# Three stages of a graph and mixture-of-experts kernel as one program per engine, without meetings between the stages

## The chip, the cores and the metric

The kernel runs on one core of a Trainium2 chip. A core has five engines with a program each: TensorE (PE; its weight loads are listed as PEld), VectorE (DVE), ScalarE (ACT), GpSimd (POOL) and SyncE (SP). They meet through semaphores. DMAs are issued by SyncE, ScalarE or GpSimd, from within their programs, and are carried by 16 DMA engines. The metric is the device time of one execution in microseconds. Before the change the median of three runs is 1347.26 us (1346.75 to 1348.27).

## The reference

A batch of 1250 nodes with 1024 features passes four residual steps; each first normalises every row (`_layernorm`).

```python
x = x + _L0_gnn_ref(ln(x))     # graph step: h = x W^T + b, summed over edges with 1/sqrt(deg) on both ends
x = x + _L0_ffn_ref(ln(x))     # 8 experts, top 2 of a softmax: gelu(x w1 + b1) w2 + b2, weighted
x = x + _L1_gnn_ref(ln(x))     # two layers h W_self + mean(h of neighbours) W_neigh + b, relu between
x = x + _L1_ffn_ref(ln(x))     # gated layer with weights in {-1, 0, 1} and rows in whole numbers up to 127
```

20000 edges (src, dst) are the same in both graph steps. What matters here is the second line: each node picks two of eight experts. The kernel gathers the normalised rows of an expert's nodes, works on them as a dense block, and brings each result row back to its node.

## The kernel before, in words

Nodes are cut into NT = 10 tiles of 128 rows. Products are made in 16-bit pieces: each operand is split into a high and a low half, and three products of halves make one. ScalarE makes the high half of an operand (`split`, `put`, `hi`), VectorE the low one.

The kernel has three functions, each of which opens a block (`nc.Block()`) with one program for each engine:

- `front` (line 137): counts the edges into a matrix (B0, and turned in B1), does the first graph step, and routes. Per tile VectorE computes the slots (`settle`), and GpSimd scatters the tile's normalised rows with two indirect DMAs (`send`, line 335) into `xs` in device memory, at 336 slots per expert (GROUP), counted by `sent[j % 6]`. At the end VectorE writes `passes_i`, the number of passes over the experts that the fullest expert needs, here one.
- `experts` (line 885): for each expert e, TensorE turns three chunks of 112 rows (`turn`, line 1101), does `first` (96 matmuls, line 1116) and, for each chunk, `second` (24 matmuls, line 1131); the turn of expert e + 1's chunk i stands ahead of `second(e, i)`. ScalarE copies the turned rows (`put`, line 1045), applies gelu (`hidden`, lines 1052 and 1054) and splits weights (line 1041); VectorE does the low halves (1160, 1164, 1169) and writes the result chunk into one of two buffers (`leave`, line 1178, counted by `y_out`). SyncE loads the first three chunks of rows, b1 and all weights (four stage buffers, each load waiting for `w_lo` of the load four before). GpSimd issues all other transfers: gathers of the next rows (`rows_in`, line 974), the biases (979), and the stores of result chunks to `results` (`store`, line 983, chunk m = 3e + i, counted by `stored[m % 2]`). At the end every engine reads `passes_i` (`value_load`) and branches past the code of further passes; GpSimd does so only when all stores have landed. ScalarE's program begins with a wait for b1 (`b1_in`).
- `tail` (line 1251): GpSimd fetches the two result rows of each node with indirect DMAs (`fetch`, line 1354, two per tile, four buffers), VectorE adds them (`merge`, line 1674) and takes the row statistics, GpSimd computes the root (line 127 and following), ScalarE norms (1429, 1435), VectorE takes the low half (1702), TensorE turns the tile (1529) and multiplies (`first`, line 1542). Ahead of that TensorE sums the degrees in a row product (line 1549), which waits for a memset of GpSimd (1349). Then follow the second graph step and the last layer.

Between the functions stands `end_phase` (lines 71 to 75):

```python
nc.clear_and_free_semaphores(held)
nc.all_engine_barrier()
held.clear()
```

## Time and profile before

| | us |
|---|---|
| median of three runs | 1347.26 |
| the profiled execution's own time | 1344.99 |
| its span, first to last instruction | 1343.2 |
| TensorE busy | 1230.9 (92%) |
| VectorE busy | 699.1 (52%) |
| ScalarE busy | 408.8 (30%) |
| GpSimd busy | 203.4 (15%) |

The page cuts the span into 40 slices of 33.6 us and gives the busy tenths of each engine and the granted clock of TensorE. TensorE shows 9 in nearly all of them; low ones stand at the start and the end, in slice 11 (1, at clock 5 of 10, where the front ends) and in slices 19 and 20 (6 and 6, where the experts end). In the rows below, a timeline row gives the start and the length of an instruction, its engine and line, and in brackets how long the engine sat idle before it and for whom. An engine's name with a q is its sequencer: there stand DMA issues, register loads, branches and drains. "To landing" is the time from a DMA's issue until its semaphore.

### The profile page before, as it was taken

Reading aid. Unit: us, or ns where it says so; the run is one execution under the profiler, and the core shown is the slowest. Engines: PE = TensorE matmul, PEld = TensorE weight load, DVE = VectorE, ACT = ScalarE, POOL = GpSimd, SP = SyncE. Lnnn points to the kernel's source line nnn. Section 1 sums busy time; section 2 is a strip of 40 time slices with the busy share of each in tenths; the row PEclk is TensorE's granted clock in tenths of the full one; section 3 lists DMA queues with packets and bytes.
Section 4 is the critical chain, followed back from the end, with each engine's and each line's share of the span. In section 5 each row is a group of like instructions: output and inputs, shape, how many; then the busy total and the mean of one; then the engine's idle time right before and its main releaser. Section 6 shows DMA issues by size and latency. Waiting matters only on the chain.

```text
span 1343.2 us, 18022 instructions
## 1 busy us (share of the span) xinstructions
PE 1230.9 (92%) x7234; PEld 645.2 (48%) x7234; DVE 699.1 (52%) x1319; ACT 408.8 (30%) x509; POOL 203.4 (15%) x362
## 2 busy tenths in 40 slices
PE   4999999898199999996699999999999999999994
PEld 1444444354166666664244455555544444444441
DVE  7988885777354555454666152322234425445343
ACT  4323333444154444442355212222122111111111
POOL 2110110134201111100633100000000021211210
PEclk9899999999589999999699999999999999999996
DMA  9500104133777777763653200312122200101001
GB/s 374 226 17 29 32 16 139 39 132 151 265 259 238 225 233 237 239 209 113 220 195 134 79 32 32 125 63 94 32 87 94 95 24 19 45 32 63 32 16 44
DMA packets 53082, 158.91 MB, mean 118 GB/s; under 512 B 6106, under 2 KB 6362, under 8 KB 52992
## 3 DMA queue, kind: packets, MB, share of 16 engines
q1 hardware_dynamic: 35616, 94.04, 20.0%
q0 software_dynamic: 15936, 58.40, 13.2%
q10 hardware_dynamic: 1440, 5.24, 1.0%
q8 instruction: 59, 0.97, 0.3%
q14 instruction: 31, 0.25, 0.1%
HBM read 109.55 MB, written 48.11 MB: 117 GB/s over the span
## 4 chain that ended last, share of the span: by engine, by line
PE 49%; DVE 1%; DMA 1%; ACT 0%; POOL 0%; issue 0%; DVEq 0%; POOLq 0%
PE ps_t L1542 8%; PE ps_t L1566 8%; PE ps_t L1584 8%; PE ps_t L1614 8%; PE ps_t L1576 6%; PE ps_t L1633 6%; PE ps_t L1653 3%; PE ps_t L1662 1%; PE ps_t L1529 1%; DMA BIG<-results,slot_i 1%; PE ps_t L1623 0%; DVE BIG L1768 0%; PE ps_t L1641 0%; POOL rstd L130 0%; DVE ffn_vmax L1803 0%
## 5 line engine op out<-in xcount | busy, mean ns | idle before, releaser
L1131 PE MATMUL ps_e<-BIG 128*112 128x512 f16 x576 | 128.0, 379 | 0.0
L494 PE MATMUL ps_l<-BIG 128*128 128x512 f16 x480 | 115.8, 394 | 1.1 <-DVE BIG L636 1.1
L1116 PE MATMUL ps_e<-BIG 128*128 128x336 f16 x768 | 113.0, 310 | 1.0 <-ACT BIG L1045 1.0
L1160 DVE SCALAR_TENSOR_TENSOR BIG<-BIG 128x1024 f16<-128x1024 f32 x68 | 82.3, 1223 | 57.0 <-ACT BIG L1041 56.8
L1542 PE MATMUL ps_t<-BIG 128*128 128x512 f16 x480 | 107.4, 385 | 1.2 <-issue 1.2
L1614 PE MATMUL ps_t<-BIG,X 128*128 128x512 f16 x480 | 105.2, 379 | 0.0
L1566 PE MATMUL ps_t<-BIG 128*128 128x512 f16 (+1 forms) x576 | 105.2, 344 | 0.0
L1584 PE MATMUL ps_t<-BIG,X 128*128 128x512 f16 x480 | 103.9, 379 | 0.0
L1131 PEld LDWEIGHTS ps_e<-BIG 128*112 128x112 f16 x576 | 73.4, 130 | 45.6
L536 PE MATMUL ps_l<-BIG 128*128 128x512 f16 x400 | 89.5, 384 | 5.6 <-DVE X L776 4.5
L1116 PEld LDWEIGHTS ps_e<-BIG 128*128 128x128 f16 x768 | 75.4, 99 | 38.6 <-issue 2.3
L1633 PE MATMUL ps_t<-BIG,B 128*128 128x512 f16 x400 | 88.0, 379 | 0.0
L1576 PE MATMUL ps_t<-B,X 128*128 128x512 f16 (+1 forms) x480 | 87.8, 344 | 0.0
L127 POOL TENSOR_SCALAR rstd<-mv 128x1 f32<-128x1 f32 x40 | 22.4, 560 | 400.3 <-DVE mv L122 400.2
L1566 PEld LDWEIGHTS ps_t<-BIG 128*128 128x128 f16 x576 | 56.4, 98 | 47.6
L494 PEld LDWEIGHTS ps_l<-BIG 128*128 128x128 f16 x480 | 45.2, 101 | 64.2 <-issue 17.7
L1542 PEld LDWEIGHTS ps_t<-BIG 128*128 128x128 f16 x480 | 47.0, 99 | 57.4 <-issue 3.0
L1614 PEld LDWEIGHTS ps_t<-BIG,X 128*128 128x128 f16 x480 | 46.9, 98 | 56.7
L1584 PEld LDWEIGHTS ps_t<-BIG,X 128*128 128x128 f16 x480 | 46.9, 98 | 56.3
L1041 ACT ACTIVATE BIG<-BIG 128x1024 f16<-128x1024 f32 x68 | 69.2, 1044 | 1.0 <-DMA BIG<-n 0.7
L1576 PEld LDWEIGHTS ps_t<-B,X 128*128 128x128 f16 x480 | 46.9, 98 | 39.6
L536 PEld LDWEIGHTS ps_l<-BIG 128*128 128x128 f16 x400 | 38.8, 99 | 52.8 <-DVE X L776 5.0
(226 smaller groups left out, 1636.9 us busy)
## 6 DMA issues: line engine op xcount, KB each, us to landing
BIG<-w SPq DMA_DIRECT2D x60, 512.0 KB, 4.5
xs<-BIG SPq DMA_DIRECT2D x3, 3584.0 KB, 31.8
results<-BIG POOLq DMA_DIRECT2D x24, 448.0 KB, 5.0
g_row<-xs POOLq DMA_DIRECT2D x21, 448.0 KB, 6.5
X<-x SPq DMA_DIRECT2D x18, 512.0 KB, 7.4
stage_t<-s SPq DMA_DIRECT2D x32, 256.0 KB, 3.2
rows<-BIG SPq DMA_DIRECT2D x10, 512.0 KB, 2.6
xres<-X ACTq DMA_DIRECT2D x10, 512.0 KB, 4.4
```

The costliest lines, as they stand in the source:

```text
L494: mm = pe.matmul(h_ps[:, h, :], xT[:, j % 2, a, k, :], w[:, k, b, h * HALF:(h + 1) * HALF], start=bool(first and (j or i % 3 == 0)), stop= ...
L536: return pe.matmul(sum_ps(2 * n + h), B0[:, m, n * P:(n + 1) * P], N[:, m, a, h * HALF:(h + 1) * HALF], start=(m == 0 and a == 0), stop=(m ...
L1041: act.activation(part, src, ACT.Copy, scale=WS).then_inc(w_hi, 1)
L1116: mm = pe.matmul(h_ps[m % 2], w1s[:, k, b, f * P:(f + 1) * P], xT[:, e % 2, a, k, :], start=(k == 0 and a + b == 0), stop=(k == KD - 1 and ...
L1131: mm = pe.matmul(y_ps(m)[:, h * HALF:(h + 1) * HALF], hT[:, a, k, i * UNIT:(i + 1) * UNIT], w2s[:, k, b, h * HALF:(h + 1) * HALF], start=( ...
L1160: dve.scalar_tensor_tensor(lo_, src, WS, hi_, ALU.mult, ALU.subtract).then_inc(w_lo, 1)
L1542: mm = pe.matmul(ps[:, 4 + 2 * (j % 2) + h, :], XT[:, k, a, j * P:(j + 1) * P], halves[:, h, k, b, :], start=(k == 0 and a + b == 0), stop ...
L1566: mm = pe.matmul(self_ps[:, c_:c_ + wd_], halves[:, 2 if i < 4 else 0, k, b, at], XT[:, k, a, c_:c_ + wd_], start=(k == 0 and a + b == 0), ...
L1576: mm = pe.matmul(agg_ps[:, c_:c_ + wd_], G0[:, j, a, i * P:(i + 1) * P], B1[:, j, c_:c_ + wd_], start=(j == 0 and a == 0), stop=(j == NT - ...
L1584: mm = pe.matmul(bank1(u), HT[:, j, a, k, :], halves[:, 1 + h, k, b, :], start=(k == 0 and a + b == 0), stop=(k == KD - 1 and a == 1))
L1614: mm = pe.matmul(ps[:, 2 + h, :], HT[:, n, a, k, :], halves[:, h, k, b, :], start=(k == 0 and a + b == 0), stop=(k == KD - 1 and a == 1))
L1633: mm = pe.matmul(ps[:, 4 + h, :], B1[:, m, n * P:(n + 1) * P], G1[:, m, a, h * HALF:(h + 1) * HALF], start=(m == 0 and a == 0), stop=(m == ...
```

## The change

Each function no longer opens a block. It records its five programs in an object (`Programs`), and one block at the end runs, on each engine, the programs of front, experts and tail one after the other. Both inner `end_phase` calls and both block ends go. What they ordered is ordered by waits:

- SyncE waits for the front's sums and the sixth tile's scatters (`sent[5]`), loads the four w2 pieces of expert 0, then waits for all scatters and for `passes_ok`, and loads rows, b1 and the other weights.
- The stores, the gathers of rows and the biases are issued by ScalarE, at places written into its program. ScalarE's wait for b1 stands ahead of `hidden(0, 0)`. The two bias buffers change places.
- GpSimd, after the first result chunk, clears the semaphores of the front while the experts run, and fills `lost`, which tells (`fresh`) the others to go on to their branches. The tail gets the numbers of these semaphores.
- GpSimd waits only for the stores up to chunk 22 ahead of its branch. The tail's first two fetches read `results` only up to that chunk; the last store is waited for ahead of the third fetch. Tile 0's nodes hold ranks below 128, so their slots of the last expert lie in its first two chunks.
- In the tail, SyncE, GpSimd and TensorE wait until experts' buffers are free (`h_lo`, `x_turned`, `y_out`). The degree row is summed in PSUM banks 2 to 4 instead of 5 to 7, and the second tile's turn waits for its copy (`row_out`).

The diff, with changes of indentation left out:

```diff
+class Programs:
+  def sync(self, program):
+    self.sp = program
...
 def gnn_ffn_kernel(nc, x, src, dst, l0_w, l0_b, gate, w1, b1, w2, b2, s0, n0, c0, s1, n1, c1, wg, wu, wd, out):
...
-    held = []
+    held, cleared = [], []
     def sem(name):
-      held.append(nc.alloc_semaphore(name))
+      held.append(nc.alloc_semaphore(name, num=cleared.pop(0)) if cleared else nc.alloc_semaphore(name))
       return held[-1]
...
-        with nc.Block() as block:
+        block = Programs()
         @block.sync
...
           dve.wait_ge(passes_ok, 5)
-          dve.tensor_copy(passes_i[:, :], most[:, :])
-    front()
-    end_phase()
+          dve.tensor_copy(passes_i[:, :], most[:, :]).then_inc(passes_ok, 1)
+      block.summed, block.sent, block.passes_ok = summed, sent, passes_ok
+      block.first, block.last = e_in.num, held[-1].num
+      assert [h.num for h in held] == list(range(block.first, block.last + 1))
+      return block
-    def experts():
+    def experts(front_):
...
         g_row = sb("g_row", [P, 3, 2 * D], F16, c)
-        b2b = [BIG[:, 58496:60544].bitcast(F32), sb("b2b", [P, D], F32, c)[:, :]]
+        b2b = [sb("b2b", [P, D], F32, c)[:, :], BIG[:, 58496:60544].bitcast(F32)]
         h32 = sb("h32", [P, 2, GROUP], F32, c)
...
         moved = sem("moe_moved")
-        arrived, go = sem("moe_arrived"), sem("moe_go")
+        arrived, go, through, fresh = sem("moe_arrived"), sem("moe_go"), sem("moe_through"), sem("moe_fresh")
...
-        with nc.Block() as block:
+        block = Programs()
         @block.sync
         def _(sp):
-          def weights(q0):
-            for q in range(q0, 72):
+          def weights(q0, some):
+            for q in some:
               e, i = q // 8, q % 8
...
+          sp.wait_ge(front_.summed, 2 * NT)
+          sp.wait_ge(front_.sent[5], 32)
+          weights(4, range(4, 8))
+          for r in range(MR):
+            sp.wait_ge(front_.sent[r], 32 * ((NT - 1 - r) // MR + 1))
+          sp.wait_ge(front_.passes_ok, 6)
           rows_in()
           sp.dma_start(b1T[:, :, :], b1).then_inc(b1_in, 16)
-          weights(4)
+          weights(4, range(8, 72))
+          sp.wait_ge(fresh, 1)
           passes = sp.value_load(passes_i[0:1, 0:1], min_val=1, max_val=4)
...
               sp.sem_inc(arrived, 1)
-              sp.wait_ge(go, 1)
-              sp.sem_inc(arrived, 1)
+              sp.wait_ge(go, p)
+              sp.sem_inc(through, 1)
               rows_in()
-              weights(0)
+              weights(0, range(72))
...
         def _(pool):
-          def rows_in(e, i):
-            pool.wait_ge(x_turned, 3 * e - 2 + i)
-            pool.dma_start(g_row[0:UNIT, i, :].bitcast(F32), xs[e * GROUP + i * UNIT:e * GROUP + (i + 1) * UNIT, :]).then_inc(g_in[i], 16)
-          def bias(e):
-            if e >= 2:
-              pool.wait_ge(y_out, 3 * e - 3)
-            pool.dma_start(b2b[e % 2], b2[e:e + 1, :].broadcast_to([P, D])).then_inc(b2_in[e % 2], 16)
-          def store(m):
-            pool.wait_ge(y_out, m + 1)
-            pool.dma_start(results[m * UNIT:(m + 1) * UNIT, :], y32[0:UNIT, m % 2, :]).then_inc(stored[m % 2], 16)
+          pool.wait_ge(y_out, 1)
+          pool.dma_reset(range(front_.first, front_.last + 1))
+          pool.sem_clear(range(front_.first, front_.last + 1))
+          pool.memset(lost[:, :, :], 0.0).then_inc(fresh, 1)
-          def move():
-            bias(0)
-            bias(1)
-            for i in range(3):
-              rows_in(1, i)
-            for e in range(8):
-              for i in range(3):
-                if e + 2 < 8:
-                  rows_in(e + 2, i)
-                store(3 * e + i)
-              if e + 2 < 8:
-                bias(e + 2)
-            for s in range(2):
-              pool.wait_ge(stored[s], 16 * 12)
-          move()
+          pool.wait_ge(stored[0], 16 * 12)
+          pool.wait_ge(stored[1], 16 * 11)
           passes = pool.value_load(passes_i[0:1, 0:1], min_val=1, max_val=4)
...
               pool.wait_ge(arrived, 4)
+              pool.wait_ge(stored[1], 16 * 12)
               for s in g_in:
...
                 pool.sem_clear(s)
-              pool.sem_inc(go, 1)
-              pool.wait_ge(arrived, 8)
-              pool.sem_clear(go)
               pool.sem_clear(arrived)
-              move()
+              pool.sem_inc(go, 1)
+              for s in range(2):
+                pool.wait_ge(stored[s], 16 * 12)
...
+          def rows_in(e, i):
+            if 1 <= e < 8:
+              act.dma_start(g_row[0:UNIT, i, :].bitcast(F32), xs[e * GROUP + i * UNIT:e * GROUP + (i + 1) * UNIT, :]).then_inc(g_in[i], 16)
+          def bias(e):
+            act.dma_start(b2b[e % 2], b2[e:e + 1, :].broadcast_to([P, D])).then_inc(b2_in[e % 2], 16)
+          def store(m):
+            act.wait_ge(y_out, m + 1)
+            act.dma_start(results[m * UNIT:(m + 1) * UNIT, :], y32[0:UNIT, m % 2, :]).then_inc(stored[m % 2], 16)
           def work(q0):
...
               put(0, i)
+              if i == 0:
+                bias(0)
+                bias(1)
+              rows_in(1, i)
             for q in range(4, 8):
...
               s = 8 * e + 8
+              if e == 0 and q0 == 4:
+                act.wait_ge(b1_in, 16)
               hidden(e, 0)
+              if e:
+                store(3 * e - 1)
+                if e < 7:
+                  bias(e + 1)
               split(s, q0)
...
                   put(e + 1, i)
+                  rows_in(e + 2, i)
                 split(s + 4 + i, q0)
+                if i:
+                  store(3 * e + i - 1)
               split(s + 7, q0)
+            store(23)
-          act.wait_ge(b1_in, 16)
           work(4)
+          act.wait_ge(fresh, 1)
           passes = act.value_load(passes_i[0:1, 0:1], min_val=1, max_val=4)
...
           work(4)
+          pe.wait_ge(fresh, 1)
           passes = pe.value_load(passes_i[0:1, 0:1], min_val=1, max_val=4)
...
           work(4)
+          dve.wait_ge(fresh, 1)
           passes = dve.value_load(passes_i[0:1, 0:1], min_val=1, max_val=4)
...
               dve.scalar_tensor_tensor(weight[:, :, :].rearrange("p i j -> p j i"), rank[:, :, :], 0.0, lost[:, :, :], ALU.is_ge, ALU.mult).then_inc(idx_ok, 1)
-              dve.wait_ge(go, 1)
-              dve.sem_inc(arrived, 1)
+              dve.wait_ge(go, p)
+              dve.sem_inc(through, 1)
               work(0)
+      block.x_turned, block.h_lo, block.y_out, block.stored = x_turned, h_lo, y_out, stored
+      return block
-    def tail():
+    def tail(experts_):
...
-        row_ps = flat[:, 5 * HALF:5 * HALF + NP]
+        row_ps = flat[:, 2 * HALF:2 * HALF + NP]
         self_ps = flat[:, 0:NP]
...
-        with nc.Block() as block:
+        block = Programs()
         @block.sync
         def _(sp):
+          sp.wait_ge(experts_.h_lo, 32)
           sp.dma_start(c0T[:, :], c0).then_inc(c0_in, 16)
+          sp.wait_ge(experts_.x_turned, 24)
+          sp.wait_ge(experts_.y_out, 21)
           for n in range(48):
...
         def _(pool):
+          pool.wait_ge(experts_.h_lo, 32)
           pool.memset(ones16[:, :], 1.0).then_inc(ones_ok, 1)
...
               pool.wait_ge(added, i - 3)
-            pool.indirect_dma_start(fetched[:, i % 4, :], None, results[:, :],
+            if i == 2:
+              pool.wait_ge(experts_.stored[1], 16 * 12)
+            reach = 7 * GROUP + 2 * UNIT if i < 2 else 8 * GROUP
+            pool.indirect_dma_start(fetched[:, i % 4, :], None, results[0:reach, :],
                         bass.IndirectOffsetOnAxis(ap=slot_i[:, i % 2, i // 2:i // 2 + 1], axis=0)).then_inc(fetched_in[i % 4], 16)
...
             pe.wait_ge(lo_ok, j + 1)
+            if j == 1:
+              pe.wait_ge(row_out, 1)
             for a, free in ((0, put_hi), (1, put_lo)):
...
           pe.wait_ge(ones_ok, 1)
+          pe.wait_ge(experts_.y_out, 23)
           for m in range(NT):
...
               moments_of(dve, n, n, stats2, moments2, o)
+      return block
...
-    experts()
-    end_phase()
+    first = front()
+    middle = experts(first)
+    for h in held[:first.last - first.first + 1]:
+      nc.release_semaphore(h)
+      cleared.append(h.num)
+    del held[:len(cleared)]
     degree_row = sb("degree_row", [P, NP], F32)
-    tail()
+    last = tail(middle)
+    while cleared:
+      sem(f"left{cleared[0]}")
+    with nc.Block() as block:
+      @block.sync
+      def _(sp):
+        first.sp(sp)
+        middle.sp(sp)
+        last.sp(sp)
...
     end_phase()
```

## Rows read from the trace of the kernel before

**Rows 1.** Windows view: stretch, busy us by engine, granted clock, DMA share, GB/s.

```profile
384.00:628.00 244.00, 243.71 (x1631) 160.46 (x1628) 129.50 (x139) 108.77 (x145) 24.74 (x47) 1.00 0.70 221
...
700.00:1300.00 600.00, 600.00 (x3102) 295.03 (x3101) 231.53 (x305) 126.35 (x154) 66.24 (x109) 1.00 0.18 64
```

**Rows 2.** Timeline, TensorE after the front: start us, us; in brackets, idle before.

```profile
361.77 1.68 PE L1101 MATMUL ps_e<-ident,g_row 112*128 112x112 f16 x16 [14.52 <-DMA g_row<-xs]
...
374.51 9.70 PE L1116 MATMUL ps_e<-BIG 128*128 128x336 f16 x51 [1.01 <-ACT BIG L1045]
```

**Rows 3.** Timeline of GpSimd, SyncE, VectorE and ScalarE around the same seam.

```profile
350.44 0.95 POOL L335 DMA_INDIRECT xs<-BIG,place_i  x1 [0.30 <-issue]
...
358.01 1.26 SPq L956 DMA_DIRECT2D g_row<-xs  x3
...
363.49 0.62 DVE L1164 COPY BIG<-ps_e 128x896 f16<-128x896 f16 x1 [13.54 <-PE ps_e L1101]
...
368.04 0.92 ACT L1045 ACTIVATE BIG<-ps_e 128x896 f16<-128x896 f16 x1 [23.43 <-DMA b1T<-b]
```

**Rows 4.** The front's block end (line 237) on GpSimd: duration ns, start us.

```profile
L237 POOLq COMPARE_BRANCH  x1: 38/38/38, 354.8 to 354.8; - x1
```

**Rows 5.** Windows view around the seam: columns as in rows 1.

```profile
339.00:354.00 15.00, 1.86 (x28) 1.31 (x26) 9.08 (x58) 2.19 (x7) 7.61 (x8) 0.50 0.72 286
375.00:379.00 4.00, 4.00 (x16) 2.15 (x15) 3.57 (x4) 3.98 (x5) 0.00 (x0) 0.50 0.78 228
```

**Rows 6.** Timeline, one handover between experts, and a DMA issue on ScalarE's queue.

```profile
403.39 0.92 ACT L1045 ACTIVATE BIG<-ps_e 128x896 f16<-128x896 f16 x1 [4.11 <-PE ps_e L1101]
...
412.05 0.54 ACT L1052 ACTIVATE h<-ps_e,b1T 128x336 f32<-128x336 f32 x1 [5.86 <-PE ps_e L1116]
...
406.43 1.22 DVE L1178 SCALAR_TENSOR_TENSOR BIG<-ps_e,BIG 112x1024 f32<-112x1024 f32 x1
...
408.43 13.84 PE L1116 MATMUL ps_e<-BIG 128*128 128x336 f16 x96
...
654.65 0.35 ACTq L1430 DMA_DIRECT2D xres<-X  x1
```

**Rows 7.** Timeline between the experts and the tail: TensorE, VectorE, GpSimd.

```profile
612.01 15.70 PE L1131 MATMUL ps_e<-BIG 128*112 128x512 f16 x72
...
622.57 1.23 DVE L1178 SCALAR_TENSOR_TENSOR BIG<-ps_e,b2b 112x1024 f32<-112x1024 f32 x1 [1.69 <-PE ps_e L1131]
...
639.38 0.20 POOL L1349 MEMSET ones<- 128x128 f16 x1 [9.60 <-POOLq L74]
640.12 1.03 POOL L1354 DMA_INDIRECT BIG<-results,slot_i  x1 [0.53 <-issue]
...
646.64 1.28 DVE L1674 SCALAR_TENSOR_TENSOR X<-BIG,weight,X 128x1024 f32<-128x1024 f32 x1 [5.39 <-DMA BIG<-results,slot_i]
...
650.99 2.63 DVE L1674 SCALAR_TENSOR_TENSOR X<-BIG,weight,X 128x1024 f32<-128x1024 f32 x2
...
657.00 1.23 DVE L1702 TENSOR_TENSOR BIG<-BIG 128x1024 f16<-128x1024 f32 x1 [1.81 <-ACT BIG L1435]
...
661.39 7.53 PE L1542 MATMUL ps_t<-BIG 128*128 128x512 f16 x24 [1.22 <-issue]
```

**Rows 8.** Sequencers at the expert block's end: lines 1001, 1215, 937, duration ns, start us.

```profile
L1001 POOLq TENSOR_LOAD <-passes_i x1: 509/509/509, 632.7 to 632.7; - x1
...
L937 DVEq DRAIN  x1: 60/60/60, 631.3 to 631.3; - x1
L937 POOLq DRAIN  x1: 4463/4463/4463, 634.0 to 634.0; - x1
...
L1215 DVEq COMPARE_BRANCH  x1: 69/69/69, 628.4 to 628.4; - x1
```

**Rows 9.** DMA: stores of results from 618 to 640, and all fetches by slot_i.

```profile
results<-BIG POOLq DMA_DIRECT2D x3, 448.0 KB, 3.5
...
DMA to landing us min/median/max: 4.6/6.6/8.3
```

More of the change, by code:

```diff
@@ L876, in _ @@
[L876 to L885 removed]
+                                dve.tensor_copy(total[:, 0, :], sel[:, 0, :]).then_inc(sel_ok, 1)
@@ L1036, in _ @@
[L1036 to L1047 removed]
+                @block.scalar
@@ new lines, in work @@
+                    def work(q0):
+                        for i in range(3):
+                            turn(0, i)
+                        for e in range(8):
+                            first(e, q0)
+                            for i in range(3):
+                                if e + 1 < 8:
+                                    turn(e + 1, i)
+                                second(e, i, q0)
+                    work(4)
+                    pe.wait_ge(fresh, 1)
+                    passes = pe.value_load(passes_i[0:1, 0:1], min_val=1, max_val=4)
```

2474 lines of the change are left out of this document (1245 added, 1229 removed).

## The prediction

> **What bounds the kernel now.** I read the stretches of the windows view first: through the expert stage TensorE is busy for 243.71 of 244.00 us at granted clock 1.00 [rows 1], so nothing that only frees another engine there can shorten it. Time can only come out of the seams, the places where one block of programs ends, semaphores are cleared, all engines meet and the next block starts. The timeline of TensorE shows two. Seam A, routing to experts: the first transposes of the experts run at 361.77 after 14.52 us of waiting for gathered rows, and the first expert matmul at 374.51 [rows 2]. Seam B, experts to the second graph stage: the last expert matmul ends at 612.01 + 15.70 = 627.7 and the first dense matmul of the tail runs at 661.39 [rows 7], 33.7 us in which TensorE does only the degree-row product and some transposes. From there TensorE is full again, 600.00 of the 600 us from 700 to 1300 [rows 1], so what is gained at the start of that run is gained at the end. The front is untouched but for the last semaphore increment.
>
> **Seam A, what is removed.** GpSimd's last scatter into xs is issued at 350.44; GpSimd stands at its branch out of the block at 354.8, so by then all scatters have landed; SyncE issues the first gather of rows only at 358.01 [rows 3, 4]. The 3.2 us between are the drain, the meeting of the engines, the clearing and a second meeting. In the new program SyncE itself waits for the scatters' semaphores and issues at once: 3.2 us. The number of passes, which it also waits for, is computed beside the scatters.
>
> The second part is the wait for b1. ScalarE's first copy of turned rows, put(0,0), starts at 368.04, after 23.43 us that end with the DMA of b1T; VectorE's twin of that copy, released by the same transposes, started at 363.49 [rows 3]. The change moves that wait behind the three puts and four splits, to the first use of b1: 368.04 - 363.49 = 4.55 us. It isn't late there: b1T follows the rows on SyncE's queue as before, landing at worst 10 us after their issue (358.01 to 368.04), so near 366; the three puts alone run till 368. ScalarE now also issues the two biases and the first rows of expert 1 between those puts. An issue on its queue takes 0.35 us and stands beside a running activation in the trace [rows 6]; three are 1.05 us, and the interval between put and next put holds a transpose group of some 1.7 us anyway [rows 2]. I take 0.
>
> **Seam A, what is added.** Four loads of w2 (512 KB each, 2.1 MB) start as soon as the sixth tile's scatters have landed, near 339. Until 354 the DMA engines are busy with share 0.72 at 286 GB/s, so they have 15 x 0.28 = 4.2 us left, and full share is 286/0.72 = 397 GB/s [rows 5]. The loads need 2.1 MB/397 GB/s = 5.3 us; 1.1 us doesn't fit and delays the last scatter. Bounds: 0 (the loads take only gaps, and the queue behind 358 is emptier, which I don't count) and 5.3 (all of it ahead of the last scatter). I take 1.1, since the gaps are real and lie early in the stretch. Seam A: 3.2 + 4.55 - 1.1 = 6.65 us, from 2.5 to 7.75.
>
> The Trainium skill ("DMA: Bandwidth & Descriptors", section "Issuing engines are not separate DMA queues") says that transfers started by different engines share the same 16 engines and interleave. It speaks against this prefetch: by it the loads cut into the scatters from the start, and the price would be nearer its upper bound, which makes the sum 13.7 instead of 17.9; rival C below has that chance.
>
> **Experts.** GpSimd's stores, gathers and biases (53 DMAs) move to ScalarE's queue, in the order of its program, and a store must wait for VectorE's y_out. Look at one expert [rows 6]: put(e+1,2) at 403.39, 0.92 us long, two splits behind it, the last over by 406.19; then ScalarE waits 5.86 us until 412.05. VectorE writes the second chunk (leave) 406.43 to 407.65. In the new order the second split comes behind the store, so it runs near 408 to 409 instead of till 406.2. VectorE's split follows at 409 to 410.2 and its third leave until 411.4: all ahead of ScalarE's next duty at 412.05, and TensorE needs that split's weights only in the second matmuls, some 14 us after 408.43. Ahead of TensorE's own start at 408.43 stand only the split and put before the store, whose order doesn't change. The delay of 2.6 us per expert falls into 5.86 us of idle time: cost 0. If the cover were gone, each us beyond it costs up to 7 times, for seven handovers. GpSimd's clearing of the front's semaphores runs while it has nothing else to do: 0. The same holds for SyncE, which waits for nothing here.
>
> **Seam B.** Before, GpSimd reads the number of passes from 632.7 (the last store has landed), stands at its drain at 634.0, is held in it for 4463 ns, and after the two meetings issues the first indirect fetch at 640.12 [rows 7, 8]. Now that fetch needs only chunks up to the 23rd. VectorE writes it at 622.57 + 1.23 = 623.8; ScalarE issues the store at 623.9; these stores land in 3.5 us [rows 9]: 627.4. Reading the passes and branching takes GpSimd 632.7 to 634.0, 1.3 us: 628.7. In the old tail the memset and the register work ahead of the fetch took 0.74 us (639.38 to 640.12): 629.4. I add 0.5 for GpSimd's first indirect DMA in 280 us, an estimate with bounds 0 and 4.5 (the whole old drain reappearing as a hold of the next instruction). So the fetch starts at 629.9 instead of 640.12: 10.2 us. Its data took 646.64 - 640.12 = 6.5 us; these fetches land in 4.6 to 8.3 us, 6.6 the median [rows 9]. SyncE's four loads of tail weights, which ran beside it, now go out before 620; I take 1.0 us off, bounds 0 and 1.9. Seam B: 11.2 us, from 5.7 to 12.6.
>
> What is late next? From the merge at 646.64 to the first matmul at 661.39 the chain is merge, statistics, GpSimd's root, norm, split, transposes, copies: 14.75 us, unchanged. Tile 1's fetches now wait for the last store: VectorE's last leave follows TensorE's end at 627.7 by one leave, 1.23 us: 629.0. The store lands at 632.6, fetch 3 is issued behind fetch 2 (1.03 us and a short gap) at 633.9 and lands at 640.5 by the median; VectorE wants it at 650.99 - 11.2 = 639.8. The 0.7 us fall into the 1.81 us for which VectorE waits at 657.00 [rows 7]; only at 8.3 us would 0.6 us come through. The degree row moves to banks 2 to 4, and tile 1's transposes must wait for it; it starts near 629 when TensorE is free, ends before 639, and those transposes come after the first matmuls near 650: 0.
>
> **Sum.** 6.65 + 11.2 = 17.85 us off. The profiled span of 1343.2 becomes 1325.3; its execution took 1344.99, 1.79 us more than the span, so 1327.1. The median of the three runs is 1347.26, 2.27 above the profiled one, and the forecast goes with the median: 1347.26 - 17.85 = **1329.4 us**.
>
> **Rivals.**
> B, the hold on GpSimd stays. Its drains took 4463 ns at seam B with nothing queued, so something in that engine may need the time whatever instruction comes. Against it: the drain is gone, and with no DMA issued from GpSimd in the experts there is nothing for it to drain. Gain 17.85 - 4.0 = 13.9: 1333.4. The Trainium skill ("Runtime: NRT & Kernel Launch", section "Instruction fetch mechanics") says that a taken branch to a target outside the prefetched pages waits for a fetch of instructions. Here VectorE's branch is at 628.4 and its drain at 631.3, 2.8 us, which agrees, while GpSimd's took under 0.5 us [rows 8]; by the rule applied to GpSimd the fetch would start 2.3 us later, 1331.7, inside this rival.
> C, the w2 prefetch delays the last scatter by its full 5.3 us: gain 13.65, 1333.6.
> D, TensorE's clock comes back early at seam A. It is granted 0.50 from 375 to 379 [rows 5], after 13 us with little work, so 4 us of matmuls cost twice their time. Now the transposes follow one another closely ahead of them; if that lifts the clock before the first matmul, 2 us more come back (and up to 0.65 in the transposes): 1327.
> E, slower: ScalarE's in-order stores. It must wait for VectorE's leave, which waits for ScalarE's split of the same group; if issuing 448 KB stores from ScalarE held its program for more than the free 5.86 - 2.6 = 3.3 us, TensorE would stall at each handover. It decides from 3.3 + 17.85/7 = 5.85 us of added hold per expert; at 7 us of hold the time is 1347.26 - 17.85 + 7 x 3.7 = 1355. For it: 53 DMAs in a program that had none here. Against: 0.35 us per issue.
> F, it does nothing: the seams close only if no other wait takes over within 0.2 us of each; two independent ones can't both be masked, by the rows above.
>
> **Chances.** Forecast within 2.5 us 0.50, B 0.15, C 0.10, D 0.18, E 0.04, F 0.03. Together B and C would give 1337. Range 1323 to 1336. A measurement of this kernel tells 0.2% (2.7 us) from no change; faster by more 0.93, within 0.03, slower 0.04.
>
> **What would show it.** Right: the gather of expert 0's rows issued within 0.3 us of the last scatter's landing; ScalarE's first put within 0.2 us of VectorE's; TensorE without gaps from the first expert matmul, 253 us long as before; the first indirect fetch 2 us after TensorE's last expert matmul, before 12.4 us after it; first dense matmul about 22 us after it instead of 33.7. Wrong: gaps on TensorE at the start of an expert's first matmuls, a GpSimd instruction held for 4 us after its branch, or the scatters landing after 357.

## The result, and the profile after

The median of four runs is 1328.99 us (1328.65 to 1329.84), beside 1347.01 us (1346.50 to 1348.27) for the kernel before on the same chip: ratio 0.9873, 95% interval 0.9860 to 0.9886. The profiled execution took 1328.65 us, its span is 1326.8 us.

The page after, its first lines and one row of part 6 (to landing at the end):

```profile
span 1326.8 us, 17982 instructions
...
PE 1227.7 (93%) x7234; PEld 644.4 (49%) x7234; DVE 698.8 (53%) x1319; ACT 410.0 (31%) x509; POOL 174.6 (13%) x310
...
results<-BIG ACTq DMA_DIRECT2D x24, 448.0 KB, 4.2
```

TensorE's busy time fell by 3.2 us (1230.9 to 1227.7), and the rest of the 16.4 us between the two spans (1343.2 and 1326.8 us) is time in which it waited. The stores show as issued from ScalarE's queue.

The timeline around seam A, five engines; it answers to [rows 2, 3]:

```profile
340.30 2.08 SPq L973 DMA_DIRECT2D BIG<-w  x4
...
358.32 1.27 SPq L977 DMA_DIRECT2D g_row<-xs  x3
...
350.84 0.95 POOL L355 DMA_INDIRECT xs<-BIG,place_i  x1 [0.30 <-issue]
...
361.92 1.67 PE L1133 MATMUL ps_e<-ident,g_row 112*128 112x112 f16 x16 [14.27 <-DMA g_row<-xs]
...
370.10 16.77 PE L1148 MATMUL ps_e<-BIG 128*128 128x336 f16 x96 [1.01 <-ACT BIG L1051]
...
363.63 0.62 DVE L1197 COPY BIG<-ps_e 128x896 f16<-128x896 f16 x1 [13.29 <-PE ps_e L1133]
...
363.63 0.92 ACT L1051 ACTIVATE BIG<-ps_e 128x896 f16<-128x896 f16 x1 [18.63 <-PE ps_e L1133]
```

SyncE's first gather stands 358.32 - 350.84 = 7.48 us after GpSimd's last scatter; before it was 7.57. ScalarE's put starts with VectorE's copy, at 363.63, and no longer waits for b1T. The first expert matmul comes 8.18 us after the first transposes, before 12.74.

The timeline around seam B; it answers to [rows 7]:

```profile
608.26 15.70 PE L1163 MATMUL ps_e<-BIG 128*112 128x512 f16 x72
...
624.00 1.23 DVE L1211 SCALAR_TENSOR_TENSOR BIG<-ps_e,BIG 112x1024 f32<-112x1024 f32 x1 [1.25 <-PE ps_e L1163]
...
625.26 0.31 ACTq L1072 DMA_DIRECT2D results<-BIG  x1
...
624.78 0.20 POOL L1389 MEMSET ones<- 128x128 f16 x1 [229.56 <-issue]
...
625.51 1.01 POOL L1397 DMA_INDIRECT BIG<-results,slot_i  x1 [0.53 <-issue]
...
630.00 0.94 POOL L1397 DMA_INDIRECT BIG<-results,slot_i  x1 [2.21 <-DMA results<-BIG]
...
631.48 2.68 DVE L1720 SCALAR_TENSOR_TENSOR X<-BIG,weight,X 128x1024 f32<-128x1024 f32 x2 [3.06 <-DMA BIG<-results,slot_i]
...
646.04 6.86 PE L1587 MATMUL ps_t<-BIG 128*128 128x512 f16 x24 [1.22 <-issue]
```

TensorE ends the experts at 608.26 + 15.70 = 623.96. GpSimd's first fetch follows at 625.51, the first dense matmul at 646.04.

To see where the gain sits I cut both profiled executions at the same instructions:

| us | before | after | gain |
|---|---|---|---|
| front, to the issue of the last scatter | 350.44 | 350.84 | -0.40 |
| seam A, to the first expert matmul | 24.07 | 19.26 | 4.81 |
| of it: to the first gather | 7.57 | 7.48 | 0.09 |
| of it: to the first transposes | 3.76 | 3.60 | 0.16 |
| of it: to the first expert matmul | 12.74 | 8.18 | 4.56 |
| experts, to TensorE's end | 253.20 | 253.86 | -0.66 |
| seam B, to the first dense matmul | 33.68 | 22.08 | 11.60 |
| of it: to the first fetch | 12.41 | 1.55 | 10.86 |
| of it: to the first merge | 6.52 | 5.97 | 0.55 |
| of it: to the first dense matmul | 14.75 | 14.56 | 0.19 |
| rest | 681.81 | 680.76 | 1.05 |
| span | 1343.2 | 1326.8 | 16.4 |

By the medians the gain is 18.0 us. The profiled execution before took 1344.99, 2.0 below its median, and the one after 0.3 below its own; that is the difference. The interval of the ratio allows 15.4 to 18.9.

Three stretches in the windows view of after, the two around the rise of the clock and the experts at full clock (PE, PEld, DVE, ACT, POOL busy; granted clock; DMA share; GB/s):

```profile
374.00:376.00 2.00, 2.00 (x9) 1.07 (x8) 1.66 (x2) 0.00 (x0) 0.00 (x0) 0.50 0.89 248
...
376.00:378.00 2.00, 2.00 (x15) 1.38 (x14) 0.00 (x0) 1.29 (x2) 0.00 (x0) 0.98 0.83 307
...
384.00:623.50 239.50, 239.50 (x1604) 157.75 (x1602) 126.89 (x136) 107.79 (x142) 0.12 (x1) 1.00 0.70 226
```

And the clock's rise in the kernel before:

```profile
376.00:378.00 2.00, 2.00 (x9) 1.10 (x8) 2.00 (x3) 2.00 (x3) 0.00 (x0) 0.50 0.66 193
...
378.00:380.00 2.00, 2.00 (x12) 1.18 (x10) 2.00 (x2) 1.52 (x2) 0.00 (x0) 0.72 0.81 278
```

From 384 to the experts' end TensorE has no gap, as before [rows 1]. Its clock, after some 12 us with little work, is granted 0.50 at the first expert matmuls in both kernels. In the kernel before it rose 4.6 us into them (374.51, full from about 379), in the changed one 5.9 us into them (370.10, full from 376.0): 1.3 us more at half speed, which costs half of that. This is the 0.66 of the experts. Why the rise comes later is not shown; in after_again it comes near 375.5, 5.8 us after the first matmul at 369.71. At seam B it went the other way: 4.5 us of dense matmuls at 0.50 in the kernel before (661.39 to near 666), 3.0 in the changed one (646.04 to near 649), which gives 0.7 of the 1.05 of the rest.

### The profile page after: what moved, and what is told of

Same layout as the page of the kernel before. It is cut to its first block, busy times and chain, and to the rows that moved or that the text cites. A ratio compares the mean times of both kernels' runs of the same rounds, so it can differ in the third digit from the quotient of the medians.

```text
span 1326.8 us, 17982 instructions
## 1 busy us (share of the span) xinstructions
PE 1227.7 (93%) x7234; PEld 644.4 (49%) x7234; DVE 698.8 (53%) x1319; ACT 410.0 (31%) x509; POOL 174.6 (13%) x310
## 4 chain that ended last, share of the span: by engine, by line
PE 69%; DMA 2%; DVE 1%; ACT 1%; issue 0%; POOL 0%; POOLq 0%; DVEq 0%; SPq 0%
PE ps_e L1163 9%; PE ps_e L1148 9%; PE ps_t L1587 8%; PE ps_t L1612 8%; PE ps_t L1630 8%; PE ps_t L1660 8%; PE ps_t L1622 7%; PE ps_t L1679 7%; PE ps_t L1699 3%; PE ps_e L1133 2%; PE ps_t L1708 1%; PE ps_t L1574 1%; DMA xs<-BIG,place_i 1%; DMA BIG<-results,slot_i 0%; PE ps_t L1669 0%
```

## Seam A: the loads of w2 ate what the meetings gave

The scatters' time to landing, in the DMA view of 339 to 356, before:

```profile
xs<-BIG,place_i POOLq DMA_INDIRECT x8, 3.5
```

and after:

```profile
BIG<-w SPq DMA_DIRECT2D x4, 512.0 KB, 7.4
...
xs<-BIG,place_i POOLq DMA_INDIRECT x8, 7.3
```

The meetings are gone, but the scatters land 7.3 us after their issue, the last one too (4.1 before). SyncE does issue when they land: 350.84 + 7.3 = 358.1, and the gather is at 358.32. The theory is rival C's mechanism: the four loads of w2 (512 KB each) share the DMA engines with the scatters, whose share from 342 to 358 is 0.99. Its rival is that the queues' change of issuer or some hold at the start of the block costs the same. Two kernels differ from after in the loads alone, one in the wait for b1.

**after_again**: the changed kernel itself, beside the three others.

> The changed kernel once more, as the base for the others of this chip. Expected 1329.0 us, within 0.5.

Measured: 1328.79 us (1328.09 to 1330.24), ratio 0.9872 (0.9855 to 0.9888), seam A 19.27, experts 253.87, seam B 22.24. These three segments repeat within 0.2 us between the two executions. Over all the versions below that leave seam B alone it lies between 21.9 and 23.0 us, so a difference of less than 1.1 us there says nothing by itself.

**w2_behind_rows**: all eight loads behind the rows and b1, as before the change.

```diff
-                    weights(4, range(4, 8))
                     for r in range(MR):
...
-                    weights(4, range(8, 72))
+                    weights(4, range(4, 72))
```

> SyncE loads expert 0's four w2 pieces behind its gathers and b1 instead of ahead of the wait for the scatters. In the changed kernel the last scatter, issued at 350.84, lands 7.29 us later, at 358.13; before the change it landed within 4.4 us of its issue. Theory (bytes): the four loads fill the DMA engines and push the last scatter back by 2.9 us; without them it lands 4.4 us after issue, the gathers go out near 355.3, and the time falls by 2.9 us to 1326.1 (1325.5 to 1326.7). Rival (something of the new wait itself, the order of SyncE's waits or the meeting that is gone, makes the landing late): no change, 1329.0. Third: w2 comes too late for the second matmuls of expert 0 and the gain is lost again, with a gap of TensorE near 384.

Measured: 1326.93 us (1325.98 to 1328.24), ratio 0.9857 (0.9841 to 0.9874). The timeline of SyncE and TensorE:

```profile
354.08 1.26 SPq L977 DMA_DIRECT2D g_row<-xs  x3
...
379.39 3.59 PE L1147 MATMUL ps_e<-BIG 128*128 128x336 f16 x24 [0.79 <-ACT h L1057]
```

The last scatter was issued at 349.72, so the gather follows it by 4.36 us where after has 7.48: the loads cost 3.1 us. Seam A is 16.10. The price of having no prefetch is small: TensorE waits 0.79 us for an h of ScalarE, since the weights arrive late and three of ScalarE's splits wait for them (`DMA BIG<-w`, 0.76, 2.30 and 0.30 us). The scatters answer the rival too: without the loads, with the same waits and no meeting, the last one lands 4.1 us after its issue, as in the kernel before.

**w2_half** and **w2_half_again**, one kernel on two chips: two loads ahead of the rows, two behind.

```diff
-                    weights(4, range(4, 8))
+                    weights(4, range(4, 6))
...
-                    weights(4, range(8, 72))
+                    weights(4, range(6, 72))
```

> Only two of the four w2 pieces are loaded ahead of the wait for the scatters, the other two behind the gathers. Theory (gaps): the DMA engines have some 3.2 us of gaps between 342 and 354 in the kernel before, and two pieces need about that (four took 6.5 us), so the last scatter lands nearly as without any: within 0.6 us of the run with all four behind the rows, 1326.4. Rival (each load slows the scatters that it is interleaved with, gaps or not): half of the 2.9 us, 1327.5.

> w2_half once more, as the base for the two fills: 1327.5 us, within 1.0; last scatter's issue to first expert matmul 16.7 us, seam B 22.3 us.

Measured: 1327.98 us (1326.05 to 1329.38), ratio 0.9857 (0.9841 to 0.9874), and 1326.62 us (1323.31 to 1330.30), ratio 0.9867 (0.9844 to 0.9890). SyncE's queue in the first:

```profile
341.03 0.81 SPq L973 DMA_DIRECT2D BIG<-w  x2
...
356.37 1.27 SPq L977 DMA_DIRECT2D g_row<-xs  x3
```

The last scatter was issued at 351.63: the gather follows by 4.74 us (4.72 in the second), 0.4 more than without any load, and TensorE has no gap at all. So two loads fit into the gaps of the scatters and four don't. The idea of gaps was right and their size wrong. The four loads were issued at 340.3, their data moves from about 342, so of the stretch from 339 [rows 5] the first 3 us, with their gaps, didn't count. The windows view of before from 342 to 354, and SyncE's queue (its share of 17 us) in the DMA view of after from 339 to 356:

```profile
342.00:354.00 12.00, 0.58 (x5) 0.38 (x5) 6.68 (x45) 0.58 (x3) 5.71 (x6) 0.50 0.76 306
```

```profile
q1 hardware_dynamic: 576, 2.10, 36.1%
```

So 0.24 x 12 = 2.9 us are free where 4.2 were counted, and the four loads (2.10 MB) take 0.361 x 17 = 6.1 us of all the DMA engines where 5.3 were counted. What doesn't fit is 3.2 us, and 3.1 were measured. Two loads need 3.1 us, about what is free.

**b1_wait_first**: ScalarE's wait for b1 back at the start of its program.

```diff
+                    act.wait_ge(b1_in, 16)
                     work(4)
```

> ScalarE's wait for b1 is put back at the head of its expert program; all else as changed. Theory: b1 now lands 5.3 us after its issue at 359.6, near 364.9, since no w2 loads and no biases run beside it, and the first put could start at 363.63; the cost is 1.3 us, 1330.3. Rival: the forecast's term of 4.55 us is what the wait costs by itself, 1333.5.

Measured: 1333.09 us (1330.61 to 1334.12), ratio 0.9896 (0.9879 to 0.9914). VectorE and ScalarE:

```profile
364.79 0.62 DVE L1196 COPY BIG<-ps_e 128x896 f16<-128x896 f16 x1 [13.35 <-PE ps_e L1132]
...
366.18 0.92 ACT L1051 ACTIVATE BIG<-ps_e 128x896 f16<-128x896 f16 x1 [20.08 <-DMA b1T<-b]
```

The wait costs 366.18 - 364.79 = 1.39 us here, and seam A is 1.46 longer than after's. It cost 4.55 before. The gain of 4.56 thus has two causes: the moved wait, and b1T landing 5.3 to 5.5 us after its issue where it took 8.7 before, with GpSimd's two biases (issued at 358.54 and 359.13) and four loads of w2 issued beside it. Two other runs tell these apart. With the loads of w2 behind b1T but the biases later it took 5.9 (w2_behind_rows). With the loads ahead of the rows but the biases issued by GpSimd beside the rows again (gpsimd_issues, below) it took 10.4, in the DMA view of 340 to 370:

```profile
b1T<-b SPq DMA_DIRECT2D x1, 16.0 KB, 10.4
```

So it is the biases, which the change moved behind the first put. The stretch from the first transposes to the first expert matmul is 12.74 us in the kernel before, 9.57 with the biases moved and the wait in its old place (b1_wait_first), 9.08 with the wait moved and the biases in their old place (gpsimd_issues), and 8.18 with both. Either step alone gives 3.2 to 3.7 of the 4.56. The median is 4.3 us above after_again, of which the seam explains 1.5. The profiled execution has 1.5 more in the front, which lies ahead of the wait, and 1.9 more in the rest. That stays open.

**seam_a_met**: a meeting put back at seam A alone, with the loads behind the rows.

```diff
+        with nc.Block() as block:      # front on each engine
+            ...
+        nc.all_engine_barrier()
         with nc.Block() as block:      # experts, then tail
```

> As w2_behind_rows (w2 loads behind the gathers), but the front is a block of its own again, with the meeting of all engines at its end and one more; semaphores are still cleared while the experts run. Theory: the meetings alone cost what lay between the last scatter's landing and the gather before the change: gather 7.5 us after the last scatter's issue instead of 4.36, seam A 19.2 us (last scatter's issue to first expert matmul) against 16.1, time 1326.9 + 3.1 = 1330.0. Rival (the clearing of the semaphores was most of it): the gather comes within 1 us of 4.4.

Measured: 1331.33 us (1329.24 to 1332.21), ratio 0.9886 (0.9869 to 0.9902). GpSimd's drain at the block end put back (duration ns, start us), and TensorE:

```profile
L1867 POOLq DRAIN  x1: 1702/1702/1702, 355.5 to 355.5; - x1
```

```profile
384.59 3.59 PE L1147 MATMUL ps_e<-BIG 128*128 128x336 f16 x24 [2.67 <-ACT h L1057]
```

The gather comes 7.04 us after the last scatter, 4.36 without the meeting (w2_behind_rows): it costs 2.7 us, where 3.2 was read for the meetings and the clearing between them [rows 3, 4]. Of these 2.7, 1.7 are GpSimd's drain. The rival, that the clearing was most of it, is wrong: with the meeting and no clearing there the gather is still 2.7 us late. TensorE then loses 2.67 us at an h of ScalarE (experts 255.54), where w2_behind_rows lost 0.79. The loads stand at the same place, 10.0 us before the first expert matmul in both; here the last of the four lands 14.1 us after its issue and is split at 375.36, 5.5 us after that matmul, there it lands after 12.1 and is split 3.5 after it. So having no prefetch costs 0.8 in one execution and 2.7 in another, and with two loads ahead TensorE had no gap in either execution.

## Seam B: as computed, by another account of the drain

**seam_b_met**: a meeting at seam B alone; GpSimd issues no DMA in the experts, as in after.

```diff
         with nc.Block() as block:      # front, then experts
+            ...
+        nc.all_engine_barrier()
+        with nc.Block() as block:      # tail
```

> The changed kernel with the tail as a block of its own: all engines meet twice between experts and tail, but no engine waits for the last store to land before, and GpSimd has issued no DMA in the experts. Theory: the meeting ends when VectorE is past its branch, near 628, and the first fetch goes out near 629.5, 4 us later than without: seam B (last expert matmul to first dense one) 26.1 us against 22.1, time 1333.0; the 4.46 us drain of GpSimd of the kernel before does not come back. Rival 1: it comes back but ends beside VectorE's way, near 629: 1334. Rival 2 (the meeting itself was nearly all of the 11.6 us): seam B over 31 us, 1339 or more.

Measured: 1334.44 us (1333.10 to 1336.94), ratio 0.9915 (0.9898 to 0.9931). The drains at the block end put back:

```profile
L1868 POOLq DRAIN  x1: 126/126/126, 624.2 to 624.2; - x1
...
L1868 DVEq DRAIN  x1: 66/66/66, 627.0 to 627.0; - x1
...
L1868 ACTq DRAIN  x1: 80/80/80, 629.0 to 629.0; - x1
```

GpSimd's drain takes 126 ns, not the 4463 of before [rows 8], and ScalarE, which now has issued the same 53 DMAs, drains in 80 ns. The drain at the end of the kernel shows that the DMAs issued by GpSimd make the difference: in after and in gpsimd_issues (below) GpSimd issues the same 32 DMAs in the tail, and in the second 47 more in the experts, behind the clearing of the semaphores. In after:

```profile
L1868 POOLq DRAIN  x1: 3767/3767/3767, 1300.8 to 1300.8; - x1
```

In gpsimd_issues:

```profile
L1871 POOLq DRAIN  x1: 7519/7519/7519, 1305.0 to 1305.0; - x1
```

The second takes 3752 ns longer, 80 ns for each of the 47, although they had landed more than 650 us before; the 4463 ns are 84 for each of 53. So it is not that the last store had only just landed. The drain with which the clearing of the semaphores begins is an exception (207 ns at 394.2 in after, with 20 scatters before it), and why is open.

The first fetch still comes 6.96 us after TensorE's end, 5.4 later than in after: now ScalarE ends the meeting at 629.0. Its last store is issued at 624.70 (its landing isn't waited for), then it reads the number of passes and branches over the code of further passes. The branches of VectorE and ScalarE:

```profile
L1249 DVEq COMPARE_BRANCH  x1: 69/69/69, 624.1 to 624.1; - x1
...
L1114 ACTq COMPARE_BRANCH  x1: 50/50/50, 625.8 to 625.8; - x1
```

VectorE's drain stands at 627.0 and ScalarE's at 629.0, 2.9 and 3.2 us after the branch, GpSimd's 0.5 us after its own at 623.7. Seam B is 28.78, 6.7 more than after's: 5.4 for the fetch, and 1.3 because the fetches' data comes later, with SyncE's first loads of the tail issued beside them (630.08 to 631.44). So of the 11.60 us gained, 6.7 come back with the meeting alone, where 4 was expected; the rest, 4.9, is what the short drain and the dropped wait for the last store give beside a meeting.

**gpsimd_issues**: no meeting, but stores, gathers and biases go back to GpSimd.

```diff
+                    move(False)      # GpSimd: bias, rows_in and store as before the change
...
-                                    rows_in(e + 2, i)      # and ScalarE's other issues
```

> The changed kernel, but GpSimd issues stores, gathers and biases again in the order that they had before the change; ScalarE issues none in the experts. GpSimd must now issue the last store ahead of its branch, so its first fetch is 2.5 us later. Theory: seam B 24.6 us against 22.1, experts as long as with ScalarE's issues (253.9), time 1331.5. Rival 1 (GpSimd is held for 4 us once it has DMAs to wind up): 1335.5. Rival 2 (ScalarE's issues cost the experts the 0.66 us that they are longer by): experts 253.2.

Measured: 1333.58 us (1329.33 to 1333.77), ratio 0.9896 (0.9878 to 0.9914). GpSimd:

```profile
627.40 0.52 POOL L1011 DMA_DIRECT2D results<-BIG  x1 [4.66 <-DVE BIG L1214]
...
629.56 1.03 POOL L1400 DMA_INDIRECT BIG<-results,slot_i  x1 [0.54 <-issue]
```

GpSimd issues the last store at 627.40 itself, and the first fetch follows only 3.71 us after TensorE's end (2.2 more than after). No hold of 4 us comes in the place of the drain. From its issue to the first merge it takes 4.45 us where after has 5.97, but VectorE then waits 0.75 us for the second fetch's data, so only 0.9 of the 2.2 us comes back, and seam B is 23.35, 1.3 more, just outside the spread of the versions that leave it alone. The experts take 253.92 (after 253.86), with no gap on TensorE in either: ScalarE's issues cost nothing. Seam A's last part is 0.9 longer (9.08), as the third chunk of rows, with the biases issued beside it, lands 9.0 us after its issue (after: 5.5). The median lies 4.6 us above after's, more than the 2.0 us of the two seams; front and rest have 2.8 in the profiled execution, without a cause that I can name.

**fetch_after_all**: the first fetch waits for the last store too.

```diff
-                        if i == 2:
+                        if i == 0:
                             pool.wait_ge(experts_.stored[1], 16 * 12)
```

> The changed kernel, but the tail's first fetch waits for the last store too (the wait stands ahead of fetch 0 instead of fetch 2). The last store lands near 630.0, the first fetch went out at 625.51. Theory: all 4.5 us come through, seam B 26.6 us, time 1333.3. Rival (tile 1 and GpSimd's roots set the start anyway): under 1.5 us.

Measured: 1332.42 us (1331.94 to 1334.25), ratio 0.9896 (0.9880 to 0.9913). GpSimd:

```profile
629.98 1.01 POOL L1397 DMA_INDIRECT BIG<-results,slot_i  x1 [5.09 <-DMA results<-BIG]
```

The fetch is 6.05 us after TensorE's end (after: 1.55), and seam B is 25.75: 3.7 more. That is what the early fetch gives. Of its 4.5 us 0.8 is paid for by the landing: beside the last store the first fetch takes 5.97 us to the merge instead of 4.45, but behind it the second merge waits 0.81 us for its data, so that the statistics of the tile come 7.9 us after the first fetch here and 8.7 in after.

## The clock, and ScalarE's spare time

**fill_a** and **fill_ab**: w2_half with matmuls without use ahead of the seam's work, 36 in TensorE's wait at seam A, in the second also 42 behind the degree row.

```diff
+                    for _ in range(36):
+                        pe.matmul(ps[:, 6, :], ident[:, :], B1[:, 0, 0:HALF], start=True, stop=True)
                     work(4)
```

> w2_half, and TensorE does 36 matmuls of 512 columns on constants into a free bank while it would wait for expert 0's rows (347.9 to 360.1). The computed outputs don't change. Theory: the clock is 0.50 until 4 to 6 us into the first expert's matmuls because TensorE stood idle before; with the fill it is 1.00 from the first transpose on. Three transpose groups shorten from 1.65 to 0.95 us and 4.5 to 6 us of matmuls to half: 2.1 + 2.6 = 4.7 us less, 1322.9. Rival 1: the gaps between the three transposes bring the low clock back, only 2 us or less gained. Rival 2: the fill runs into the rows' arrival and delays the first transpose by 1 to 2 us.

> fill_a, and 42 more such matmuls behind the degree-row product, while TensorE waits for tile 0 of the tail (631 to 642.9). Theory: clock 1.00 at the first dense matmuls: the first transposes 1.89 to 1.06 us, 3 us of matmuls at half speed to 1.5: seam B 21.4 us against 22.3, and 1.5 us less behind it: 2.3 us together, 1320.6. Rival: the clock falls again in the 3 us between fill and first transpose, no gain over fill_a.

Measured: 1327.86 us (1325.59 to 1329.60), ratio 0.9866 (0.9845 to 0.9886), and 1328.06 us (1327.14 to 1331.11), ratio 0.9875 (0.9854 to 0.9896). TensorE in fill_a, and its clock in the windows view:

```profile
347.55 10.26 PE L1178 MATMUL ps_e<-B,ident 128*128 128x512 f16 x36
...
360.80 0.96 PE L1133 MATMUL ps_e<-ident,g_row 112*128 112x112 f16 x16 [3.00 <-DMA g_row<-xs]
```

```profile
357.00:362.00 5.00, 1.76 (x20) 0.99 (x18) 0.20 (x1) 0.20 (x1) 0.00 (x0) 1.00 0.73 223
...
362.00:366.00 4.00, 2.04 (x21) 1.86 (x22) 1.05 (x2) 1.63 (x2) 0.00 (x0) 0.57 1.01 355
...
366.00:372.00 6.00, 4.99 (x28) 3.09 (x26) 3.43 (x4) 4.70 (x5) 0.00 (x0) 0.50 1.05 317
...
372.00:376.00 4.00, 4.00 (x27) 2.62 (x26) 1.82 (x2) 1.82 (x2) 0.00 (x0) 0.90 1.03 279
```

The filling works as far as it goes: the first transposes run at clock 1.00 and take 0.96 us instead of 1.67. But TensorE stood idle for 3.0 us between the filling and the transposes, and then for 1.1 us behind each group, for a copy. The clock falls at about 362.6, in the first of these gaps of 1.1 us, and the first expert matmuls (368.27) run at 0.50 again until near 372.8. Whether the idle 3.0 us or the gaps bring it down is not separated here. The scatters also landed 1.7 us later (the gather at +6.40), for which I have no cause. Seam A is 17.40 (w2_half 16.46 and 16.69): no gain. At seam B, in fill_ab, the first transposes take 1.07 us instead of 1.89, after 2.95 us of idleness, and the clock is 0.51 again from 642 to 644 and 0.50 until near 648.9; seam B is 21.78 us (fill_a 22.09), within what it varies by, and the medians show no gain.

**scalar_hold**: ScalarE repeats the last split of each handover four times ahead of it, 4.32 us of added work behind the store; it tests rival E by its price.

```diff
+                                for r in range(4):
+                                    act.activation(part_, src_, ACT.Copy, scale=WS).then_inc(hold, 1)
+                                    act.wait_ge(hold, 4 * e + r + 1)
                             split(s + 7, q0)
```

> The changed kernel with four extra activations per expert (1.05 us each, done one after the other, on the same data with the same result) ahead of the split that stands behind the second store: ScalarE's program is held some 4.5 us longer at each of seven handovers. In the changed kernel's trace ScalarE still idles 2.96 us before the next expert's first gelu, and TensorE needs that gelu only for its third group, 3.4 us later. Theory (the handover has 6.4 us to spare, not 3.3): TensorE doesn't stall, experts 253.9 to 255, time within 1 us of 1329. Rival (the forecast's reckoning, in which a hold over 3.3 us stalls TensorE one for one): 7 x 1.2 = 8.4 us or more, 1337.

Measured: 1331.75 us (1330.91 to 1333.82), ratio 0.9891 (0.9875 to 0.9908). The handover in after, without the hold (it answers to [rows 6]), and with it:

```profile
404.28 1.06 ACT L1047 ACTIVATE BIG<-BIG 128x1024 f16<-128x1024 f32 x1 [2.78 <-DVE BIG L1211]
...
408.30 0.54 ACT L1058 ACTIVATE h<-ps_e,b1T 128x336 f32<-128x336 f32 x1 [2.96 <-PE ps_e L1148]
...
404.68 5.58 PE L1148 MATMUL ps_e<-BIG 128*128 128x336 f16 x38
...
411.72 0.54 ACT L1058 ACTIVATE h<-ps_e,b1T 128x336 f32<-128x336 f32 x1
```

```profile
404.61 4.32 ACT L1113 ACTIVATE BIG<-BIG 128x1024 f16<-128x1024 f32 x4 [2.78 <-DVE BIG L1218]
...
415.19 0.52 ACT L1059 ACTIVATE h<-ps_e,b1T 128x336 f32<-128x336 f32 x1
...
415.77 3.59 PE L1155 MATMUL ps_e<-BIG 128*128 128x336 f16 x24 [0.34 <-ACT h L1059]
```

In after the split behind the store waits 2.78 us for VectorE's leave and ScalarE's idle time ahead of the gelu falls from 5.86 to 2.96 us, 2.9 against the 2.6 computed; TensorE goes from one expert to the next without a gap. With 4.32 us on top TensorE loses 0.34 us at six handovers, 2.0 us in all (experts 255.70, 1.8 more). So some 4.0 us more would have been free at each handover, neither the 3.3 of the forecast's reckoning nor the 6.4 of this run's own theory. TensorE doesn't wait for the first gelu but for the second, ahead of its last 24 matmuls. That gelu stands at 411.72 in after, 7.0 us after the expert's first matmul (404.68), and here at 415.19, 10.2 us after it (405.01): 3.1 us later, of which 1.8 come between the two gelus, where ScalarE waits 2.32 us at its third store for VectorE's leave, itself held up by the late split.

## Why the prediction was right

The forecast was 1329.4 us and the median is 1328.99. That it is so close is partly chance: in the profiled executions the steps give 16.4 us, not 17.85 (seam A -1.84, seam B +0.40, experts -0.66, front -0.40, rest +1.05), and the execution before was a low one. By its own steps:

- **Seam A, meetings 3.2 less prefetch 1.1.** The step that was mis-sized. Removed 2.7 (seam_a_met) to 3.3 (the last scatter's landing to the gather: 3.5 before, 0.2 after), given back 3.1 (w2_behind_rows); net 0.09 instead of 2.1. The failure is in "so they have 15 x 0.28 = 4.2 us left" and "The loads need 2.1 MB/397 GB/s = 5.3 us": the gaps were counted from 339, before any load could use them, so that 2.9 us were free, and the loads took 6.1. A delay of 1.1 was forecast and 3.1 came. The bounds (0 to 5.3) held it. One of the prediction's own signs of being wrong, the scatters landing after 357, did show: the last landed at 358.1. Of rival C the mechanism was right, with three fifths of its size. The Trainium skill ("DMA: Bandwidth & Descriptors", section "Issuing engines are not separate DMA queues") says that transfers of different issuers share the DMA engines and interleave; the trace agrees (time to landing 3.5 to 7.3 us), though two of the four loads cost only 0.4 us.
- **Seam A, b1: 4.55.** Measured 4.56, but its cause was given in half. The prediction gave all of it to the moved wait, which alone brings 3.7 (gpsimd_issues); that the biases moved too makes b1T land earlier, which alone brings 3.2 (b1_wait_first), and the two overlap. The term came out all the same because it was read from VectorE's copy, which doesn't depend on what holds up b1T; with the biases left in their place it would have been 3.7.
- **Experts: 0.** TensorE has no gap, and neither the issues (gpsimd_issues) nor the order (2.9 of 5.86 us) cost anything. The clock took 0.66, for which there was no term.
- **Seam B, 11.2.** Measured 11.60: the fetch 10.86 earlier (10.2 forecast, with 0.5 added for GpSimd's first indirect DMA, of which nothing is seen), the landing 0.55 shorter (1.0), the chain from merge to matmul 14.56 for 14.75. The third fetch is issued at 630.00, when the last store has landed, and delays nothing.
- **Rival B** (a hold stays on GpSimd) is false: register load at 623.4 and memset at 624.78, no instruction held. The Trainium skill ("Runtime: NRT & Kernel Launch", section "Instruction fetch mechanics") says that a taken branch out of the prefetched pages waits for a fetch of instructions. With VectorE's 2.8 us for it [rows 8] GpSimd's first fetch would have come 2.3 us later. On GpSimd nothing of it is seen, its branch at 624.27 and the memset 0.5 us later; VectorE and ScalarE in seam_b_met, 2.9 and 3.2 us from branch to drain, agree with it, and as no meeting waits for them any more, they cost nothing.
- **Rival D** (the clock returns before the first matmul) is false, and fill_a shows why it would be hard to bring about. **E** is false at after's load, and a hold costs less than computed: 4.32 us more cost 0.34 per handover, where 3.3 us of room would have made it 1.0. **F** is false.

Of the versions run, w2_half and w2_behind_rows have a shorter seam A with experts, 269.9 to 270.6 us against 273.1, in three profiled executions against two. Their medians are 0.8 and 1.9 us below after_again's on the same chip, but the intervals of the ratios overlap: the trace tells them apart, the times don't.

## What to carry to other kernels

When a meeting between stages is removed, ask what will be released earlier and share the DMA engines with the transfer at the end of the chain: a prefetch is free only in the gaps after its own data starts to move, and here two of four loads fitted there. At the two seams the long drain was GpSimd's, after it had issued DMAs (1.7 and 4.5 us; ScalarE's was 0.08 after the same 53). So moving the issues and removing the meeting both take that drain off the path, and their gains overlap: at seam B the issues moved under a meeting gave 4.9 us, the meeting removed with the issues left on GpSimd 10.3, and both 11.6. Terms of one profiled execution are compared with terms of another by cutting both at the same instructions, since front and rest differed by 2 to 3 us between executions for no reason of the change.

## What was not expected of the hardware

- GpSimd's drain at a block's end took 4463 ns with 53 DMAs issued by that engine before it, 1702 ns in seam_a_met (after 20 scatters), and 126 ns in seam_b_met, where it had issued none since the clearing of the semaphores. At the kernel's end it took 3767 ns after 32 DMAs (after) and 7519 after 79 (gpsimd_issues), more than 200 us after the last of them.
- From the issue of the first fetch to the first merge pass 4.45 us when it is issued 2.2 us behind the last store (gpsimd_issues) or when that has landed (fetch_after_all), 5.97 when it is issued 0.25 us behind it (after), and 6.24 in seam_b_met, where SyncE's first loads of the tail start with it. Counted to the statistics, which need both fetches, it is 7.8 to 7.9, 8.7 and 10.0 us: a fifth to two fifths of a later start came back.
- TensorE's clock fell to 0.50 although it had been kept busy for 10 us, when 3.0 us of idleness and groups of transposes with waits of 1.1 us between them followed.
